# One language-model block in one kernel: router probabilities turned by TensorE and written to DRAM as whole rows, with the row transfers ordered ahead of the transposes and the counting moved up to a step later

## The chip, the cores and the metric

The kernel runs on one core of a Trainium2 chip, as one program. The metric is the device time in microseconds (us). The core has five engines with a queue of instructions each: TensorE (PE in the profile), VectorE (DVE), ScalarE (ACT), GpSimd (POOL) and SyncE (SP), which here only starts DMA transfers. An engine works through its own queue in order; engines wait for each other, and for DMA transfers, by semaphores.

## The reference

Eight sequences of 256 tokens with 192 channels pass through three parts. The first embeds the tokens and runs one attention head and an MLP, each with a norm over the whole sequence. The second is a causal attention with 12 heads of 16 channels. The third, which the change touches, is a routed feed-forward part: four experts, each of which takes the 128 tokens of a sequence with the highest probability for it.

```
h = tok(x)                                   # embed, one-head attention, MLP
h = h + attn(layernorm(h))                   # causal, 12 heads
x = layernorm(h)                             # input of the routed part
probs = softmax(x @ w_router.T)              # (8, 256, 4)
gate, idx = top_k(swapaxes(probs, 1, 2), 128)   # per sequence and expert: 128 of 256 tokens
y = layernorm(x) * gamma1 + beta1
# expert e sees the first 24, 48, 96, 192 channels of its tokens
h1 = sum over experts of chosen * (mask_e(y) @ w1.T + b1)
x_mlp, qkv = h1[..., :768], h1[..., 768:]
y2 = concat(gelu(x_mlp), attention_12_heads(qkv))
z = sum over experts of chosen * gate * mask_e(y2 @ w2.T + b2)
out = h + x + z[..., :192] + z[..., 192:]
```

Which tokens an expert takes is found by counting: a token is chosen if fewer than 128 of the sequence's 256 tokens have a higher probability for that expert (ties go by position).

## The kernel before

The tokens of a sequence lie in two halves of 128 partitions. The work is a pipeline over the eight sequences in three loops: the token loop (0 to 146 us), the causal loop and the feed-forward (FFN) loop. In a step of a loop each engine's program works on several sequences at different stages: `new` (first products, first scores, maxima), `mid` (second scores, exponentials, values, normalisation) and `back` (projection, norm, router). The order on each engine is written out by hand, by the functions `causal_step` and `ffn_step` of that engine.

Steps are counted here as VectorE's program counts them: step j of the causal loop has sequence j as `new` (j = 0 to 7). Step 8 already has sequence 0 of the FFN loop as `new`, step 9 its sequence 1, and so on to step 15. In VectorE's queue the mark of a step is L1077 in `split_queries`, the first work on the products of its `new` sequence. TensorE makes these products (`front_product`) from xT, the transposed input. Sync's `transpose_x` (L441 to L446) brings xT by two DMA transposes from XS, which GpSimd's `stage` or, in the FFN loop, `stage_masked` (L365) has written. So XS for a step's products has to be done in the step before.

The route of the probabilities, by `ROUTE_GROUPS` (sequences 0; 1, 2; 3, 4; 5, 6; 7):

- At the end of a step VectorE starts the softmax of a group (`choice_start`), ScalarE makes the exponentials (`choice_exp`, L796), and VectorE writes the probabilities PR at the start of the next step (`choice_probs`, L1137 to L1146), in steps 3, 5, 7, 9 and 10.
- Each token lies on a partition of its own in PR. The counting needs all 256 probabilities of an expert along the free dimension, on every partition. `rows_to_dram` (L448 to L453) writes them to a DRAM tensor, one DMA for each sequence and half, with elements of 4 bytes. `rows_to_all` (L455 to L460) reads a sequence's 1024 values back, to all 128 partitions (512 KB), into ROWS. There is one ROWS buffer, so it waits until the sequence before has been counted (`ranked`).
- VectorE counts (`rank`, L1148 to L1161): for each expert and half one instruction at L1158, which compares and sums. Eight of them make a sequence. Sequence 0 is counted in steps 4 and 5 and sequence 1 in steps 6 and 7 (two instructions before L1077 and two behind `first_heads`, L1094); sequence n from 2 on in step n + 6, behind L1094 and behind the first maximum.
- GpSimd's `conclude` (L352 to L363, its first instruction is L356) turns the counts of sequence n into masks; it is the first part of `stage_masked(n)`, which runs in step n + 7 or before, and whose last instruction is L343.

Sync's queue holds all the transposes, row transfers and stores in one order. In the causal loop the rows of a group are written behind the transposes of sequence 4 or 6, and read back directly behind; in the FFN loop they stand behind `transpose_x` and `store` of the same turn (L483 to L486). `rows_to_all` waits for the writes of its own group alone, not for others that have been started ahead of it.

Of the kernel before, what the change touches and what calls it, by code (L numbers as in the profile page):

```python
# [26 lines left out]
ALU = mybir.AluOpType  # L27
# [3 lines left out]
P = 128  # L31
# [45 lines left out]
def build(nc, d):  # L77
    with ExitStack() as ctx:
# [150 lines left out]
        ROWS = w1c_raw[:, 0:TOKENS * EXPERTS].rearrange("p (e t) -> p e t", e=EXPERTS)  # L229
        rows_dram = nc.dram_tensor("route_rows", (SEQS, EXPERTS, HALVES, P), F32).ap()  # L230
# [8 lines left out]
        ld_ln, ld_rows, ld_w2 = sem("ld_ln"), sem("ld_rows"), sem("ld_w2")  # L239
# [47 lines left out]
        rows_out, rows_made, ranked, routed, concluded = sem("rows_out"), sem("rows_made"), sem("ranked"), sem("routed"), sem("concluded")  # L287
# [64 lines left out]
        def conclude(eng, on, n):  # L352

            chosen = own[:, 0, :, 0:EXPERTS]
            eng.wait_ge(ranked, n + 1)
            on.tensor_scalar(chosen, RANK[n % 2][:], CAP - 0.5, None, ALU.is_lt).then_inc(concluded, 1)  # L356
            on.tensor_scalar(own[:, 1, :, 0:EXPERTS], PR[:, :, n, :], 1 / UP, None, ALU.mult).then_inc(concluded, 1)
            eng.wait_ge(concluded, 4 * n + 2)
            on.tensor_tensor(own[:, 1, :, 0:EXPERTS], own[:, 1, :, 0:EXPERTS], chosen, ALU.mult).then_inc(concluded, 1)
            eng.wait_ge(concluded, 4 * n + 3)  # L360
            on.tensor_tensor(both[:, :, :, 0:EXPERTS], own[:, :, :, 0:EXPERTS], own[:, :, :, 1:EXPERTS + 1], ALU.add).then_inc(concluded, 1)
            eng.wait_ge(concluded, 4 * n + 4)
            on.tensor_tensor(MG[:, :, :, n, :], both[:, :, :, 0:EXPERTS], both[:, :, :, 2:EXPERTS + 2], ALU.add).then_inc(routed, 1)  # L363

        def stage_masked(eng, on, n, s):  # L365
# [8 lines left out]
            eng.wait_ge(routed, n + 1)  # L374
# [43 lines left out]
        def _(sp):  # L418
# [14 lines left out]
            sp.dma_start(wproj[:], d["wproj"]).then_inc(ld_rows, 16)  # L433
            sp.dma_start(wrout[:], d["wrout"]).then_inc(ld_rows, 16)
            sp.dma_start(gamma[:, 0, :], d["gamma"].partition_broadcast(P)).then_inc(ld_rows, 16)
            sp.dma_start(beta[:, 0, :], d["beta"].partition_broadcast(P)).then_inc(ld_rows, 16)
# [1362 lines left out]
```

## Time and profile before

| | us |
|---|---|
| median of 3 runs (lowest, highest) | 539.16 (537.8, 539.61) |
| the profiled execution, its own time | 541.46 |
| its span, from the first to the last instruction | 539.5 |
| PE busy in the span | 423.8 |
| DVE busy | 336.8 |
| ACT busy | 261.6 |
| POOL busy | 231.1 |
| mean granted TensorE clock, as a share of full speed | 0.908 |

The page of the profile gives each engine's busy time, the chain of work that ended last, and the costliest groups of instructions with the idle time just before them and what ended it. The trace answers more closely: the timeline of one engine, the waits of all engines, the windows of a stretch. A wait is put down to the releaser that came last by the profile; "issue" and "remote" are waits for which the trace names none. In row names, `ln1b<-w1c_raw` and the like at L1158 are the counting (ROWS lies in `w1c_raw`, the compared bits go to unused tiles), `route_rows` is the DRAM tensor, `SPq` is Sync's queue.

### The profile page before, as it was taken

What the parts mean: (1) busy time and instruction counts of PE and PEld (TensorE: products, weight loads), DVE (VectorE), ACT (ScalarE), POOL (GpSimd) and SP (SyncE); (2) the same over time, 40 slices, a digit from 0 to 9 for tenths busy, and PEclk for the clock granted to TensorE, in tenths of its full rate; (3) what the DMA queues carried; (4) which work ended last, traced back from release to release, by engine and by line L of the source; (5) the groups of instructions that cost most, each with busy time, mean ns of one, the idle gap of its engine ahead of it and who ended that gap; (6) DMA issues with size and microseconds to landing.
All of it is one profiled execution on the core that took longest, in us unless ns stands there. A gap on an engine that the chain in (4) does not pass through costs nothing.

```text
span 539.5 us, 10781 instructions
## 1 busy us (share of the span) xinstructions
PE 423.8 (79%) x4112; PEld 314.5 (58%) x4112; DVE 336.8 (62%) x774; ACT 261.6 (48%) x405; POOL 231.1 (43%) x391
## 2 busy tenths in 40 slices
PE   0998888864678899299659864977788999999895
PEld 0877776753545666265537532836474775867564
DVE  5017587688566688279358837667758777754601
ACT  0112555553234744336525451384746659477570
POOL 3713155455506236156324835153665163521423
PEclk9999799996679999789969995789899999999978
DMA  4942000000000111110111032002123021020000
GB/s 169 387 161 103 1 1 1 0 19 0 19 2 2 21 22 21 39 21 2 21 40 21 11 25 83 3 2 28 34 34 100 2 75 21 16 35 16 1 16 30
DMA packets 33332, 21.68 MB, mean 40 GB/s; under 512 B 26914, under 2 KB 31108, under 8 KB 32644
## 3 DMA queue, kind: packets, MB, share of 16 engines
q1 hardware_dynamic: 32516, 19.45, 14.0%
q0 software_dynamic: 768, 1.57, 0.8%
q8 instruction: 32, 0.52, 0.5%
q14 instruction: 16, 0.13, 0.1%
HBM read 15.21 MB, written 1.61 MB: 31 GB/s over the span
## 4 chain that ended last, share of the span: by engine, by line
PE 30%; DVE 10%; issue 8%; DMA 8%; ACT 7%; POOL 6%; SPq 3%; another core or an unknown queue 1%; POOLq 0%; DVEq 0%; ACTq 0%
PE PS L1285 24%; DMA w1c_raw<-route_rows 4%; DMA route_rows<-PR 3%; PE PS L1444 3%; ACT PT L774 3%; SPq L446 2%; DVE QS L1103 2%; PE PS L1519 2%; PE PS L1315 2%; DVE QS L1068 1%; ACT QT L765 1%; POOL PT L601 1%; DVE pos L1158 1%; SPq L453 1%; ACT QS L753 1%
## 5 line engine op out<-in xcount | busy, mean ns | idle before, releaser
L1103 DVE TENSOR_REDUCE QS<-PS 128x4 f16<-128x1024 f32 (+2 forms) x88 | 100.5, 1177 | 32.8 <-PE PS L1285 31.5
L774 ACT ACTIVATE PT<-PS 128x1024 f32<-128x1024 f32 (+1 forms) x88 | 84.6, 996 | 23.9 <-PE PS L1285 23.9
L1285 PE MATMUL PS<-QT 64*128 64x256 f16 (+1 forms) x768 | 64.9, 268 | 23.8 <-DVE QS L1103 12.7
L1444 PE MATMUL PS<-ident,QS 128*128 128x128 f16 x576 | 41.9, 232 | 34.2 <-DVE QS L1068 29.0
L1285 PEld LDWEIGHTS PS<-QT 64*128 64x128 f16 x768 | 24.9, 95 | 62.2 <-issue 22.8
L1444 PEld LDWEIGHTS PS<-ident,QS 128*128 128x128 f16 x576 | 37.2, 105 | 38.7 <-issue 27.4
L524 POOL TENSOR_TENSOR rstd<-rv,half_neg 128x2 f32<-128x2 f32 x24 | 18.1, 756 | 85.5 <-DVE rv L986 85.0
L1285 PE MATMUL PS<-PT,VA 128*32 128x256 f32 (+1 forms) x768 | 51.6, 374 | 3.4 <-POOL PT L601 3.4
L643 POOL TENSOR_TENSOR fold<-H,fold 128x512 f16<-128x512 f32 x24 | 27.5, 1177 | 54.8 <-ACT H L873 54.8
L601 POOL TENSOR_SCALAR_AFFINE_SELECT PT<-PT 128x1536 f32<-128x1536 f32 x16 | 24.9, 1556 | 38.9 <-ACT PT L774 33.6
L791 ACT COPY OT<-PS 96x512 f32<-96x512 f32 x16 | 9.3, 581 | 66.2 <-PE PS L1315 66.2
L671 ACT COPY PT<-PS 97x512 f32<-97x512 f32 x24 | 14.0, 585 | 46.0 <-PE PS L1315 35.9
L1285 PE MATMUL PS<-xT,w 128*128 128x256 f16 (+1 forms) x240 | 32.3, 292 | 1.8 <-ACT PT L774 1.8
L765 ACT COPY QT<-PS 128x1024 f16<-128x1024 f16 x16 | 16.2, 1012 | 35.2 <-PE PS L1444 29.1
L1158 DVE SCALAR_TENSOR_TENSOR ln1b<-w1c_raw,PR,ln1w 128x256 bf16<-128x256 f32 x24 | 11.2, 510 | 35.0 <-DMA w1c_raw<-route_rows 25.4
L1285 PEld LDWEIGHTS PS<-PT,VA 128*32 128x32 f32 x768 | 19.7, 112 | 22.5 <-issue 16.4
L1285 PE MATMUL PS<-PT 128*128 128x192 f32 (+2 forms) x128 | 28.6, 369 | 4.1 <-DVE PT L1026 3.9
L1285 PEld LDWEIGHTS PS<-xT,w 128*128 128x128 f16 (+1 forms) x240 | 23.6, 104 | 10.2 <-ACT PT L774 3.9
L780 ACT COPY OR<-PS 128x768 f32<-128x768 f32 x16 | 12.7, 791 | 34.0 <-PE PS L1285 34.0
L1094 DVE COPY QT<-PS 128x1024 f16<-128x1024 f16 x32 | 20.8, 684 | 10.6 <-PE PS L1444 10.4
L1285 PEld LDWEIGHTS PS<-PT 128*128 128x128 f32 (+2 forms) x128 | 23.1, 198 | 6.5 <-DVE PT L1026 4.9
L1285 PE MATMUL PS<-wqkv,xT 128*128 128x192 f16 x240 | 26.4, 271 | 0.0
(156 smaller groups left out, 939.7 us busy)
## 6 DMA issues: line engine op xcount, KB each, us to landing
w1c_raw<-route_rows SPq DMA_DIRECT2D x8, 512.0 KB, 4.8
fold<-in_fold_l SPq DMA_DIRECT2D x2, 1158.0 KB, 5.6
H<-in_w SPq DMA_DIRECT2D x1, 1536.0 KB, 15.5
out<-h SPq DMA_DIRECT2D x8, 192.0 KB, 2.1
fold<-in_w SPq DMA_DIRECT2D x1, 1344.0 KB, 5.8
fold<-in_fold_r SPq DMA_DIRECT2D x1, 1152.0 KB
w1c_raw<-in_w SPq DMA_DIRECT2D x1, 672.0 KB, 15.4
PT<-in_wqkv SPq DMA_DIRECT2D x1, 576.0 KB, 13.3
```

Source lines behind the costliest of these rows:

```text
L524: nc.gpsimd.tensor_tensor(out, var, half_neg[:, 0:var.shape[1]], ALU.pow).then_inc(sig_out.sem, 1)
L601: nc.gpsimd.affine_select(out=v, in_=v, compare_op=ALU.is_ge, fill=zero, base=0, pattern=[[0, HEADS], [1, P]], channel_multiplier=-1).then ...
L643: nc.gpsimd.tensor_tensor(hidl[s][:, ks], hidf[:, ks], hidh[s][:, ks], ALU.subtract).then_inc(S["hl"].sem, 1)
L671: nc.scalar.copy(dst, src).then_inc(made.sem, 1)
L765: nc.scalar.copy(QT[s][:, 8:, :].rearrange("p a b -> p (a b)"), bank(2).bitcast(F16)).then_inc(S["kTs"].sem, 1)
L774: nc.scalar.activation(dst, pair_view(6 - 2 * (k % 2), nh // 2, w), ACT.Exp, scale=SCALE).then_inc(S["exp"].sem, 1)
L780: nc.scalar.copy(OR[s][:].rearrange("p a b -> p (a b)"), bank(4, 2)[:, 0:GROUPS * TOKENS]).then_inc(S["or"].sem, 1)
L1094: nc.vector.tensor_copy(QT[s][:, 4 * g:4 * g + 4, :].rearrange("p a b -> p (a b)"), bank(g).bitcast(F16)).then_inc(S["qTs"].sem, 1)
L1103: nc.vector.tensor_reduce(dst, pair_view(2 * (k % 2), nh // 2, w), AX.X, ALU.max, negate=True).then_inc(S["max"].sem, 1)
L1158: k = nc.vector.scalar_tensor_tensor(above[e * HALVES + h], ROWS[:, e], PR[:, h, n, e:e + 1], tie[:, h], ALU.subtract, ALU.is_gt, accum_ou ...
L1285: return nc.tensor.matmul(out, l, r, start=start, stop=stop, skip_group_check=free)
L1444: i = nc.tensor.transpose(dst[:, j * TOKENS + h * P:j * TOKENS + (h + 1) * P], QS[s][:, h, 2 * b:2 * b + 2, :].rearrange("p a b -> p (a b) ...
```

## The change

The probabilities of a group are now turned by TensorE. `choice_rows` makes two transposes into PSUM bank 0, so that a partition holds one sequence and expert with all 256 tokens (4 or 8 partitions for a group of one or two sequences). ScalarE's `choice_copy` copies that to RW in SBUF, and Sync writes RW to DRAM with one DMA of 4 or 8 rows of 1 KB for each group. TensorE waits for the copy before `front_T` writes bank 0 again.

In Sync's queue the row transfers stand ahead of the transposes of their turn, and those of sequences 1 to 7 are read back one turn later. `rows_to_all` waits for its own group's one write. The counting of sequence 0 begins behind `first_heads` of step 4 and ends early in step 6; sequence 1 is counted in steps 7 and 8, sequence n from 2 on in step n + 7. Two semaphores are merged into others: `ld_rows` into `ld_ln` (whoever waited for four loads, or for the other four, now waits for eight) and `concluded` into `routed`.

```diff
             def rows_to_dram(g):
                 a, b = ROUTE_GROUPS[g]
-                sp.wait_ge(probs_made, g + 1)
-                for n in range(a, b):
-                    for h in range(HALVES):
-                        sp.dma_start(rows_dram[n, :, h].rearrange("e p -> p e"), PR[:, h, n, :], allow_slow_non_contiguous=True).then_inc(rows_out, 16)
+                sp.wait_ge(rows_copied, g + 1)
+                sp.dma_start(rows_dram[a:b].rearrange("n e h p -> (n e) (h p)"), RW[0:(b - a) * EXPERTS]).then_inc(rows_out, 16)
...
-                sp.wait_ge(rows_out, 16 * HALVES * [b for a, b in ROUTE_GROUPS if a <= n < b][0])
+                sp.wait_ge(rows_out, 16 * (1 + [a <= n < b for a, b in ROUTE_GROUPS].index(True)))
...
             for n in range(SEQS):
-                transpose_x(B_, b_x_landed, n, n % 2, B_["v"], B_["v"].freed(n))
                 if n == 4:
                     rows_to_dram(0)
                     rows_to_all(0)
                 if n == 6:
                     rows_to_dram(1)
+                if n == 7:
                     rows_to_all(1)
+                transpose_x(B_, b_x_landed, n, n % 2, B_["v"], B_["v"].freed(n))
...
             for n in range(SEQS):
+                if n in (0, 2, 3):
+                    rows_to_dram((2, None, 3, 4)[n])
+                if 1 <= n < SEQS - 1:
+                    rows_to_all(n + 1)
                 if n < 2:
                     transpose_x(C_, c_x_landed, n, n, B_["v"], B_["v"].done(SEQS - 2 + n))
...
                     store(n - 4, n % 2)
-                if n in (0, 2, 3):
-                    rows_to_dram((2, None, 3, 4)[n])
-                if n + 2 < SEQS:
-                    rows_to_all(n + 2)
...
-                    pool.wait_ge(ld_ln, 64)
+                    pool.wait_ge(ld_ln, 8 * 16)
...
+            def choice_copy(g):
+                a, b = ROUTE_GROUPS[g]
+                act.wait_ge(rows_turned, g + 1)
+                if g:
+                    act.wait_ge(rows_out, 16 * g)
+                nc.scalar.copy(RW[0:(b - a) * EXPERTS], bank(0)[0:(b - a) * EXPERTS, 0:TOKENS]).then_inc(rows_copied, 1)
...
                 for g in groups_at(1, j):
                     choice_probs(g)
-                if 4 <= j <= 7:
-                    rank((j - 4) // 2, 2 * (j % 2))
+                if j in (5, 6, 7, 8):
+                    rank(*((0, 1), (0, 3), (1, 0), (1, 2))[j - 5])
...
+                if j in (4, 5, 7, 8):
+                    rank(*((0, 0), (0, 2), None, (1, 1), (1, 3))[j - 4])
+                if 9 <= j <= SEQS + 6:
+                    rank(j - 7, 0)
+                    rank(j - 7, 1)
...
+            def choice_rows(g):
+                a, b = ROUTE_GROUPS[g]
+                pe.wait_ge(probs_made, g + 1)
+                for h in range(HALVES):
+                    i = nc.tensor.transpose(bank(0)[0:(b - a) * EXPERTS, h * P:(h + 1) * P], PR[:, h, a:b].rearrange("p a b -> p (a b)"), ident[:])
+                i.then_inc(rows_turned, 1)
...
                     mid_s2(B_, CAUSAL2, *mid, (3,))
+                for g in groups_at(1, j):
+                    pe.wait_ge(rows_copied, g + 1)
                 if new:
                     front_T(S, *new)
```

Sync's queue around the transposes of sequence 4, whose products open step 4. Before:

```order
L446 DMA_TRANSPOSE xT0<-XS0 128x4x128 [waits b_v,b_xc]
L446 DMA_TRANSPOSE xT0<-XS0 128x4x128
L453 DMA route_rows<-PR 128x4x1 [waits probs_made]
L453 DMA route_rows<-PR 128x4x1
L460 DMA w1c_raw<-route_rows 128x1024 [waits rows_out]
```

And now:

```order
L452 DMA route_rows<-RW 4x256 [waits rows_copied]
L459 DMA w1c_raw<-route_rows 128x1024 [waits rows_out]
L447 DMA_TRANSPOSE xT0<-XS0 128x4x128 [waits b_v,b_xc]
L447 DMA_TRANSPOSE xT0<-XS0 128x4x128
L447 DMA_TRANSPOSE xT1<-XS1 128x4x128 [waits b_v,b_xc]
```

The write and the read of the rows have moved from behind the two transposes to ahead of them, and the write is one DMA of four rows.

TensorE's queue in step 3, from the products of sequence 3 to `front_T`, as it is now (L1547 is `choice_rows`, L1455 is `front_T`):

```order
L1296 MATMUL PS<-wqkv,xT1 128x192 x19
L1547 MATMUL PS<-ident,PR 4x128 [waits probs_made]
L1547 MATMUL PS<-ident,PR 4x128
L1296 MATMUL PS<-QT0 128x256 [waits b_exp]
L1296 MATMUL PS<-QT0 128x256 x3
L1296 MATMUL PS<-wqkv,xT1 128x192 [waits b_h2]
L1296 MATMUL PS<-wqkv,xT1 128x192 x9
L1296 MATMUL PS<-QT0 128x128 [waits b_exp]
L1296 MATMUL PS<-QT0 128x128 x7
L1455 MATMUL PS<-ident16,QS1 128x128 [waits b_lo,b_hi,rows_copied]
```

The two turning instructions and one more semaphore at `front_T` are new; all else stands as before.

VectorE's queue in step 8, from `first_heads` (L1094) to the maxima (L1103). Before:

```order
L1094 COPY QT0<-PS 128x1024 [waits c_qkT,b_s2]
L1094 COPY QT0<-PS 128x1024 [waits c_qkT]
L1158 SCALAR_TENSOR_TENSOR ln1b,RANK0<-w1c_raw,PR,ln1w 128x256 [waits ranked,routed,rows_made,tiles_set]
L1158 SCALAR_TENSOR_TENSOR ln1b,RANK0<-w1c_raw,PR,ln1w 128x256 x2
L1158 SCALAR_TENSOR_TENSOR ln1w,RANK0<-w1c_raw,PR,ln1w 128x256
L1103 TENSOR_REDUCE QS0<-PS 128x2x2 [waits c_s1]
```

And now:

```order
L1105 COPY QT0<-PS 128x1024 [waits c_qkT,b_s2]
L1105 COPY QT0<-PS 128x1024 [waits c_qkT]
L1169 SCALAR_TENSOR_TENSOR pos,RANK1<-w1c_raw,PR,ln1w 128x256
L1169 SCALAR_TENSOR_TENSOR w1c_raw,RANK1<-w1c_raw,PR,ln1w 128x256
L1114 TENSOR_REDUCE QS0<-PS 128x2x2 [waits c_s1] x6
```

The counting of sequence 2, with its wait for `rows_made`, has left step 8 for step 9; the end of sequence 1's counting stands in its place, without a wait for rows.

## Rows read from the trace of the kernel before

**Rows 1.** Page, part 4: the chain that ended last, by line
```profile
PE PS L1285 24%; DMA w1c_raw<-route_rows 4%; DMA route_rows<-PR 3%; PE PS L1444 3%; ACT PT L774 3%; SPq L446 2%; DVE QS L1103 2%; PE PS L1519 2%; PE PS L1315 2%; DVE QS L1068 1%; ACT QT L765 1%; POOL PT L601 1%; DVE pos L1158 1%; SPq L453 1%; ACT QS L753 1%
```

**Rows 2.** Waits: engine and line, releaser: us in total, times, longest
```profile
DVE ln1b L1158 <- DMA w1c_raw<-route_rows: 25.4, 3, 10.5
...
DVE ln1b L1158 <- issue: 9.7, 2, 7.1
...
ACT QT L765 <- remote: 5.3, 2, 3.0
```

**Rows 3.** Chain that ended last, in order of time: start, us, what
```profile
208.74 1.19 SPq L446
...
213.07 8.47 DMA route_rows<-PR
221.56 4.93 DMA w1c_raw<-route_rows
...
259.89 9.29 DMA route_rows<-PR
...
298.44 0.98 ACT X L705 x2
```

**Rows 4.** Windows from one step's L1077 to the next's; columns in the engines' order
```profile
182.29:199.65 17.36, 16.61 (x205) 11.23 (x203) 14.78 (x35) 9.71 (x16) 7.95 (x13) 1.00 0.08 17
199.65:227.40 27.75, 18.97 (x234) 12.89 (x231) 14.78 (x31) 14.11 (x22) 11.53 (x17) 0.91 0.17 30
227.40:246.34 18.94, 15.97 (x180) 11.22 (x180) 15.71 (x45) 7.18 (x12) 8.67 (x14) 0.87 0.08 16
246.34:273.87 27.53, 18.26 (x227) 12.30 (x224) 15.25 (x39) 13.51 (x22) 11.56 (x16) 0.93 0.15 30
273.87:293.16 19.29, 16.53 (x180) 11.36 (x180) 15.62 (x43) 7.19 (x12) 8.68 (x14) 0.83 0.08 16
313.15:345.69 32.54, 20.66 (x186) 14.62 (x185) 20.38 (x51) 8.51 (x15) 13.32 (x25) 0.69 0.21 42
371.16:397.58 26.42, 20.88 (x231) 14.86 (x230) 17.57 (x35) 14.80 (x22) 14.90 (x35) 0.94 0.16 31
397.58:422.93 25.35, 21.29 (x248) 15.38 (x248) 17.86 (x35) 14.96 (x21) 11.52 (x27) 1.00 0.25 61
422.93:444.84 21.91, 20.76 (x248) 15.35 (x248) 16.35 (x34) 14.97 (x21) 9.94 (x23) 1.00 0.17 48
```

**Rows 5.** Timeline of PE: start, us, line, operation, [idle before and releaser]
```profile
202.14 1.50 PE L1444 MATMUL PS<-ident,QS 128*128 128x128 f16 x24
...
229.75 2.72 PE L1444 MATMUL PS<-ident,QS 128*128 128x128 f16 x24 [10.36 <-DVE QS L1068]
...
312.11 1.84 PE L1285 MATMUL PS<-w,xT 128*128 128x192 f16 x20 [2.41 <-DMA xT<-XS]
```

**Rows 6.** Timeline of DVE: the last count of step 12
```profile
432.63 0.48 DVE L1158 SCALAR_TENSOR_TENSOR w1c_raw<-w1c_raw,PR,ln1w 128x256 bf16<-128x256 f32 x1
```

**Rows 7.** Timeline of POOL: the first norm, and three times `conclude`
```profile
44.19 2.31 POOL L560 TENSOR_TENSOR PT<-PT,ln1w 128x384 f32<-128x384 f32 x1 [0.59 <-DVE PT L971]
...
303.37 0.26 POOL L356 TENSOR_SCALAR own<-RANK 128x8 f32<-128x8 f32 x1
...
325.64 0.25 POOL L356 TENSOR_SCALAR own<-RANK 128x8 f32<-128x8 f32 x1
...
437.23 0.25 POOL L356 TENSOR_SCALAR own<-RANK 128x8 f32<-128x8 f32 x1
```

**Rows 8.** Timeline of ACT in step 11
```profile
402.36 0.49 ACT L760 ACTIVATE VA<-PS 128x384 f32<-128x384 f32 x1 [1.50 <-remote]
```

**Rows 9.** Timeline of Sync's queue: the last of the eight first loads
```profile
19.14 0.43 SPq L436 DMA_DIRECT2D beta<-in_beta  x1
```

**Rows 10.** DMA issues by line: KB each, median us to landing
```profile
out<-h SPq DMA_DIRECT2D x8, 192.0 KB, 2.1
...
beta<-in_beta SPq DMA_DIRECT2D x1, 96.0 KB, 13.7
```

More of the change, by code:

```diff
@@ L238, in build @@
         ld_idx, ld_pos, ld_const, ld_fold = sem("ld_idx"), sem("ld_pos"), sem("ld_const"), sem("ld_fold")
-        ld_ln, ld_rows, ld_w2 = sem("ld_ln"), sem("ld_rows"), sem("ld_w2")
+        ld_ln, ld_w2 = sem("ld_ln"), sem("ld_w2")
         ld_w1 = sem("ld_w1")
@@ L286, in build @@
         sub_made, exp_made, probs_made = sem("sub_made"), sem("exp_made"), sem("probs_made")
-        rows_out, rows_made, ranked, routed, concluded = sem("rows_out"), sem("rows_made"), sem("ranked"), sem("routed"), sem("concluded")
+        rows_turned, rows_copied, rows_out, rows_made, ranked, routed = sem("rows_turned"), sem("rows_copied"), sem("rows_out"), sem("rows_made"), sem("ranked"), sem("routed")
         def groups_at(offset, j):
@@ L355, in conclude @@
             eng.wait_ge(ranked, n + 1)
[L356 to L362, printed above, removed]
+            on.tensor_scalar(chosen, RANK[n % 2][:], CAP - 0.5, None, ALU.is_lt).then_inc(routed, 1)
+            on.tensor_scalar(own[:, 1, :, 0:EXPERTS], PR[:, :, n, :], 1 / UP, None, ALU.mult).then_inc(routed, 1)
+            eng.wait_ge(routed, 5 * n + 2)
+            on.tensor_tensor(own[:, 1, :, 0:EXPERTS], own[:, 1, :, 0:EXPERTS], chosen, ALU.mult).then_inc(routed, 1)
+            eng.wait_ge(routed, 5 * n + 3)
+            on.tensor_tensor(both[:, :, :, 0:EXPERTS], own[:, :, :, 0:EXPERTS], own[:, :, :, 1:EXPERTS + 1], ALU.add).then_inc(routed, 1)
+            eng.wait_ge(routed, 5 * n + 4)
             on.tensor_tensor(MG[:, :, :, n, :], both[:, :, :, 0:EXPERTS], both[:, :, :, 2:EXPERTS + 2], ALU.add).then_inc(routed, 1)
@@ L432, in _ @@
             sp.dma_start(wqkv_raw, d["wqkv"]).then_inc(ld_w2, 16)
[L433 to L436, printed above, removed]
+            sp.dma_start(wproj[:], d["wproj"]).then_inc(ld_ln, 16)
+            sp.dma_start(wrout[:], d["wrout"]).then_inc(ld_ln, 16)
+            sp.dma_start(gamma[:, 0, :], d["gamma"].partition_broadcast(P)).then_inc(ld_ln, 16)
+            sp.dma_start(beta[:, 0, :], d["beta"].partition_broadcast(P)).then_inc(ld_ln, 16)
             sp.dma_start(w1c_raw[:], d["w1"][:, 2]).then_inc(ld_w1, 16)
@@ L643, in ffn_step @@
                         nc.gpsimd.tensor_tensor(hidl[s][:, ks], hidf[:, ks], hidh[s][:, ks], ALU.subtract).then_inc(S["hl"].sem, 1)
-            pool.wait_ge(ld_rows, 4 * 16)
+            pool.wait_ge(ld_ln, 8 * 16)
             def ties():
@@ L814, in causal_step @@
                     front_qk(S, *new)
+                for g in groups_at(2, i):
+                    choice_copy(g)
                 if mid:
@@ L848, in ffn_step @@
                     front_qk(S, *new)
+                for g in groups_at(2, SEQS + i):
+                    choice_copy(g)
                 if mid:
@@ L1155, in rank @@
                     if n >= 2:
[L1156 removed]
+                        dve.wait_ge(routed, 5 * (n - 1))
                 for h in range(HALVES):
@@ L1428, in first_products @@
             def first_products():
-                pe.wait_ge(ld_rows, 4 * 16)
+                pe.wait_ge(ld_ln, 8 * 16)
                 pe.wait_ge(dve_consts, 15)
@@ L1553, in causal_step @@
                     front_product(S, *new, *W, 1)
+                for g in groups_at(1, j):
+                    choice_rows(g)
                 if mid:
@@ L1562, in causal_step @@
                     mid_s2(B_, CAUSAL2, *mid, (3,))
+                for g in groups_at(1, j):
+                    pe.wait_ge(rows_copied, g + 1)
                 if new:
@@ L1660, in ffn_step @@
                     front_product(S, *new, *W, 1)
+                for g in groups_at(1, SEQS + j):
+                    choice_rows(g)
                 if tail:
@@ L1667, in ffn_step @@
                     mid_s2(S, FULL, *mid, (2,))
+                for g in groups_at(1, SEQS + j):
+                    pe.wait_ge(rows_copied, g + 1)
                 if new:
```

15 lines of the change are left out of this document (5 added, 10 removed).

## The prediction

> **What bounds the kernel now.** I read the chain that ended last, by line, first. Beside TensorE's products the reader is to see two DMA entries that are no load of data: the broadcast of the rows (w1c_raw<-route_rows, 4%) and the write ahead of it (route_rows<-PR, 3%), with Sync's transposes L446 at 2% [rows 1]. Next come the waits of all engines: VectorE's counting at L1158 waits 25.4 us in three stalls for the broadcast and 9.7 us in two for which no releaser is named, 35.1 us in all [rows 2]. Before L1158 VectorE can only be waiting for rows, tie tiles and counts that it made itself, so I take the 9.7 us for late rows as well. The chain in order of time shows why they are late: Sync starts the transposes of sequence 4 at 208.74, although the probabilities are written before L1077 of step 3 (199.65); only then come the write of the rows (213.07, 8.47 us) and the broadcast (221.56, 4.93 us) [rows 3]. Last I read the windows from one L1077 to the next [rows 4]. Step 2 has no counting and takes 17.36 us, steps 3 and 5, which end in a wait for rows, 27.75 and 27.53; step 8 takes 32.54; steps 10 and 11 take 26.42 and 25.35 where step 12, undisturbed, takes 21.91. VectorE holds up all engines there: its counts stand in its queue ahead of the work that feeds TensorE.
>
> **The waits that go.** After the change the probabilities are turned in step 3 behind the products and copied by about 202; the write is issued then. Its cost is not in the trace. The nearest rows are a store of 192 KB, 2.1 us [rows 10], and the write as it is, up to 9.29 us [rows 3]. I take 2.1, since both stores write whole runs. Then the rows stand on all partitions at 202 + 2.1 + 4.9 and the time of two issues, about 210. The first count now comes behind `first_heads` of step 4, some 4 us after L1077, and L1077 can be at 199.65 + 17.36 = 217.0. Even at 9.29 us the rows would land near 217, and Sync, held until 212, would start the transposes 3 us later than now, just in time for products that begin at 216. So this wait goes at either end of the range. The same holds of the later groups, whose rows have most of a step between landing and use. What is late next is the wait that step 2 already has, for TensorE's products.
>
> - Step 3: 27.75 - 17.36 = 10.4 us. Step 5: 27.53 - 17.36 = 10.2 us.
> - Steps 4 and 6 begin with a slow TensorE: `front_T` took 2.72 us behind an idle 10.36 us, against 1.50 us in step 3 [rows 5], and the granted clock in these windows is 0.87 and 0.83 of full speed (part of the time at 1.2 GHz instead of 2.4), against 1.00 in step 2 [rows 4]. Without the idle stretch 1.2 us go in each, 2.4 us; what is left (17.7 and 18.1) is step 2's length and a few short instructions.
> - Step 8: its count of sequence 2, which waited longest among the unnamed (7.1) [rows 2], leaves the step. Late next are the transposes of FFN sequence 1. GpSimd's `conclude` stood at 325.64; of ScalarE's two waits for "remote", 5.3 us, the longer one of 3.0 belongs to step 10 and the other, 2.3, lies ahead of this `conclude` [rows 2], so I put it at 323.4. In step 7 the way from `conclude` (303.37) over XS and the transposes to the first product (312.11) took 8.74 us [rows 5, 7], and from that product to L1077 it is 313.15 - 312.11 = 1.04. So the next L1077 comes at 323.4 + 8.7 + 1.0 = 333.1, not at 345.69: 12.5 us.
> - Step 10: what it needs more than step 12 is two activations L705, 0.98 us [rows 3], so 22.9 instead of 26.42: 3.5 us. Step 11: 25.35 - 21.91 = 3.4 us [rows 4].
>
> Together 10.4 + 10.2 + 2.4 + 12.5 + 3.5 + 3.4 = 42.4 us. Steps 7 and 9 I leave as they are.
>
> **What is added.** In five steps TensorE makes two small transposes and ScalarE one copy of 256 columns, ahead of exponentials that TensorE waits for. Neither is in the trace. ScalarE's copies are bounded above by L760 with 384 columns, 0.49 us [rows 8], below by nothing; 24 fp16 transposes take 1.50 us, so two cost 0.1, and no more than 0.5 as fp32 [rows 5]. At worst 1.0 in each step, 5 us; at best all is hidden under the wait of `front_T` for VectorE's halves of the keys. I take 0.35 a step, 1.8 us, nearer to the copy alone, since the turning stands where TensorE mostly waits for VectorE. Behind the new waits of TensorE for `probs_made` and `rows_copied` stand all its products, but the probabilities are written before L1077 of the same step, which itself precedes the halves that `front_T` needs.
>
> **What is moved at no cost.** The number of counts is the same, eight a sequence. In steps 12 and 13 eight counts lie inside 21.91 us, so that they cost nothing in steps 9 to 14 either. The copies' waits for earlier writes are a step old. The merged `ld_ln` makes GpSimd's first norm wait for `beta` too: issued at 19.14, landed 13.7 us later near 33 [rows 9, 10], while the norm starts at 44.19 [rows 7]: 11 us of cover. Merging `concluded` takes no instruction away.
>
> The counts a step later do move something: `conclude` of sequence n now has to follow the counts of its own step. In step 12 the last count ends at 432.63 + 0.48 = 433.1 [rows 6]; with 8.74 to the product and 1.04 to L1077 that is 442.9, against L1077 at 444.84 [rows 4]. So it fits with 1.9 us to spare. GpSimd now stands at 437.23 only because its queue had other work ahead [rows 7]; that work moves behind `conclude`, and its users (the second product of the FFN, the stores) stand in the next step. On Sync the broadcast for the next sequence starts with the same counts and is 4.93 us long, so it is over when XS is done, 4.9 us after them.
>
> **Sum.** 42.4 - 1.8 = 40.6 us. The profiled execution took 541.46 (span 539.5), so it becomes 500.9; the median of the runs is 2.3 us lower, 539.16, and becomes 498.6.
>
> **A rule against part of it.** ScalarE's stalls without a releaser (5.3 us in two, and 1.50 in step 11) [rows 2, 8] all fall where row writes and a broadcast are in flight, and I let them go with the long writes. The Trainium skill (DMA: Bandwidth & Descriptors, Queues, rings and completion order) says that each DMA engine takes turns between its queue rows, a packet at a time. By that, a load on a queue of its own is not stuck behind Sync's writes, and these stalls could have another cause and stay; no row here shows what they waited for. That is the second rival.
>
> **Rivals.**
> 1. The forecast: the waits go and nothing takes their place. 498.6, of its own accord 493 to 504 (copies free or at 5 us; up to 4 us more if step 9, 25 us long, shrinks as well). Chance 0.70.
> 2. ScalarE's unnamed stalls stay: 5.3 + 1.5 = 6.8 us come back [rows 2, 8], 505.4. For it: no releaser. Against: none in step 12, which has a broadcast but no row writes. Chance 0.13.
> 3. The spare 1.9 us in the FFN steps is not enough: the transposes run behind the broadcast instead of after it and land up to 4.9 us later, 3.0 us a step over the spare, in steps 11 to 14: 12 us, 510.6. Chance 0.09.
> 4. The change doesn't bring the rows in time in the FFN loop: steps 8, 10 and 11 keep their length and only the first two stalls and their cold starts go: 10.4 + 10.2 + 2.4 - 1.8 = 21.2, so 518. For it: the two unnamed waits. Chance 0.04.
> 5. Slower: with counts and `conclude` in one step, TensorE waits for xT in each of steps 9 to 14, long enough that the clock falls too, as it did in step 8 (0.69 [rows 4]). At the price of the first two stalls (10.3 us a step) that is 6 x 10.3 = 62 us, 560. It decides from 40.6 / 6 = 6.8 us a step, that is transposes 8.7 us later than worked out, nearly twice the longest delay in rival 3. Against: the transposes' way is measured in step 7, with the same instructions. Chance 0.03.
>
> No change has 0.01: it would take a loss of just 40 us. A measurement of this kernel tells a difference from about 0.3%, 1.6 us. So faster 0.96, same 0.01, slower 0.03. The range reaches from 492 (the forecast with a little more than I count) to 512, past rivals 2 and 3; beyond it lie rivals 4 and 5 and the edges, under 2 in 10.
>
> **What would show it.** In the profile after: no wait of the counting line for w1c_raw over a microsecond; the chain without route_rows; each row write landing in 2 to 3 us, at the price of one issue; steps 3 and 5 at 17 to 18 us, `front_T` at 1.5 us in steps 4 and 6, step 8 at 20 to 21, steps 10 and 11 near 23 and 22. Rival 2 would show as ScalarE's waits for "remote" at the same places, rival 3 as TensorE idle before the FFN products behind xT<-XS in each step from 11 on, and steps over 22.5 us there. The forecast is wrong if step 12 grows, or if a wait of the counting for rows is left.

## The result, and the profile after

The changed kernel takes 502.67 us (median of 10 runs, 500.92 to 504.56), the kernel before 538.50 (10 runs, 536.31 to 543.26): a ratio of 0.9325, 95% interval 0.9294 to 0.9356. Here and below a ratio is taken from fast executions alone; one that is over 1.5% above the fastest of its kernel counts as slow. The forecast was 498.6, with a range from 492 to 512. The profiled execution took 506.76, its span is 504.8.

The chain that ended last, by line (part 4 of the page of the kernel after), answers to [rows 1]:

```profile
PE PS L1296 30%; ACT PT L774 4%; PE PS L1455 3%; PE PS L1530 2%; PE PS L1326 2%; DMA xT<-XS 1%; ACT QT L765 1%; ACT QS L753 1%; DVE QS L1079 1%; POOL PT L601 1%; DVE QT L1105 1%; DVE bsr L989 1%; POOL X L350 1%; SPq L447 1%; DVE ON L1128 1%
```

Write and broadcast of the rows (3% and 4%) have left it; TensorE's products have 30% instead of 24%. New are the transposes xT<-XS and GpSimd's work ahead of them.

The waits of the kernel after (engine and line, releaser: us in total, times, longest), against [rows 2]:

```profile
POOL own L357 <- DVE w1c_raw L1169: 47.4, 4, 13.1
...
PEld PS L1296 <- DMA xT<-XS: 6.5, 3, 3.1
```

No wait of the counting line (now L1169) for rows is left, and none for "remote" on ScalarE. GpSimd now waits for the counts, in `conclude`: 47.4 us in steps 11 to 14. They cost nothing that can be seen, since steps 11, 13 and 14 are as long as step 12 was before (21.91). TensorE waits three times for the transposes.

The steps, by windows from one L1088 to the next (span of time; length, busy us of PE, PEld, DVE, ACT, POOL, granted clock, DMA share, GB/s), against [rows 4]. The first line is step 3:

```profile
204.19:221.78 17.59, 16.77 (x207) 11.38 (x205) 14.20 (x28) 10.40 (x18) 9.92 (x16) 1.00 0.22 47
221.78:240.86 19.08, 17.35 (x212) 11.86 (x210) 17.47 (x41) 11.06 (x18) 10.52 (x15) 1.00 0.08 16
240.86:258.26 17.40, 16.20 (x200) 10.79 (x198) 15.45 (x38) 9.84 (x18) 10.54 (x15) 1.00 0.08 16
258.26:276.28 18.02, 17.27 (x213) 11.89 (x211) 15.59 (x37) 11.12 (x18) 9.95 (x15) 1.00 0.16 46
276.28:297.06 20.78, 17.02 (x198) 11.36 (x196) 15.41 (x39) 10.58 (x18) 13.10 (x25) 0.94 0.07 15
297.06:319.91 22.85, 17.38 (x186) 11.82 (x186) 17.39 (x40) 8.73 (x15) 12.54 (x25) 0.87 0.12 36
319.91:344.76 24.85, 20.16 (x229) 13.70 (x228) 18.52 (x50) 18.06 (x29) 12.19 (x24) 0.96 0.12 34
344.76:366.73 21.97, 20.26 (x240) 14.87 (x240) 17.00 (x36) 15.48 (x24) 10.50 (x22) 1.00 0.13 37
366.73:388.64 21.91, 20.72 (x246) 15.25 (x243) 16.35 (x35) 14.88 (x21) 9.89 (x22) 1.00 0.15 46
```

From L1088 of step 1 to the end of the span the kernel after takes 335.1 us, the kernel before 374.4: 39.3 us less. But step 1 begins at 169.69 instead of 165.14, so that the two spans differ by 34.7 only. The 4.55 us lie in the token loop. There the two kernels do the same work, but the granted clock of one stretch differs (windows of the kernel before first, then of the kernel after; columns as above):

```profile
80.00:120.00 40.00, 32.40 (x175) 27.35 (x173) 31.33 (x87) 22.82 (x43) 20.68 (x33) 0.96 0.02 3
```

```profile
80.00:120.00 40.00, 36.14 (x174) 31.11 (x174) 28.50 (x82) 20.23 (x37) 19.14 (x30) 0.83 0.00 1
```

TensorE is busy 3.7 us longer over as many instructions, since it ran at the lower of its two levels (1.2 GHz instead of 2.4) for more of the time.

Sync's queue in step 3 (start, us, line, operation), against [rows 3]; in the second fence the turning's two lines with the durations in ns (least, median, largest) and who waited for the copy:

```profile
206.15 0.28 SPq L452 DMA_DIRECT2D route_rows<-RW  x1
207.41 0.33 SPq L459 DMA_DIRECT2D w1c_raw<-route_rows  x1
213.43 20.25 SPq L447 DMA_TRANSPOSE xT<-XS  x4
```

```profile
L1547 PE MATMUL PS<-ident,PR x10: 270/272/273, 204.8 to 345.4; 128*8 128x128 f32 x6, 128*4 128x128 f32 x4
...
L803 ACT COPY RW<-PS x5: 344/345/346, 205.8 to 346.2; 8x256 f32<-8x256 f32 x3, 4x256 f32<-4x256 f32 x2
...
  PEld PS L1455: 1.2, 2
```

The write of whole rows takes 1.26 us from its issue to that of the broadcast, where the old one took 8.47 to land; the broadcast is issued six microseconds ahead of the transposes. The copy of 0.345 us was waited for twice, 1.2 us together.

### The profile page after: what moved, and what is told of

It reads as the page before. It is cut to its first block, busy times and chain, and to the rows that moved or that the text cites. A ratio compares the mean times of both kernels' runs of the same rounds, so it can differ in the third digit from the quotient of the medians.

```text
span 504.8 us, 10799 instructions
## 1 busy us (share of the span) xinstructions
PE 423.6 (84%) x4122; PEld 314.5 (62%) x4122; DVE 336.8 (67%) x774; ACT 262.5 (52%) x410; POOL 230.4 (46%) x391
## 4 chain that ended last, share of the span: by engine, by line
PE 36%; ACT 9%; issue 8%; DVE 7%; POOL 6%; DMA 1%; SPq 1%; POOLq 0%; DVEq 0%; ACTq 0%
PE PS L1296 30%; ACT PT L774 4%; PE PS L1455 3%; PE PS L1530 2%; PE PS L1326 2%; DMA xT<-XS 1%; ACT QT L765 1%; ACT QS L753 1%; DVE QS L1079 1%; POOL PT L601 1%; DVE QT L1105 1%; DVE bsr L989 1%; POOL X L350 1%; SPq L447 1%; DVE ON L1128 1%
## 5 line engine op out<-in xcount | busy, mean ns | idle before, releaser
L1296 PE MATMUL PS<-PT,VA 128*32 128x256 f32 (+1 forms) x768 | 49.4, 360 | 3.0 <-POOL PT L601 2.8
L1455 PE MATMUL PS<-ident,QS 128*128 128x128 f16 x576 | 39.3, 225 | 12.3 <-DVE QS L1079 8.8
L1455 PEld LDWEIGHTS PS<-ident,QS 128*128 128x128 f16 x576 | 34.8, 101 | 16.4 <-ACT QS L753 7.4
L1296 PE MATMUL PS<-xT,w 128*128 128x256 f16 (+1 forms) x240 | 30.1, 279 | 2.1 <-ACT PT L774 2.1
L1296 PE MATMUL PS<-w,xT 128*128 128x192 f16 (+1 forms) x240 | 26.5, 268 | 5.8 <-DMA xT<-XS 5.8
L1296 PEld LDWEIGHTS PS<-xT,w 128*128 128x128 f16 (+1 forms) x240 | 22.5, 99 | 9.2 <-ACT PT L774 4.1
L1296 PEld LDWEIGHTS PS<-w,xT 128*128 128x128 f16 (+1 forms) x240 | 22.2, 106 | 9.0 <-DMA xT<-XS 6.5
L1296 PE MATMUL PS<-fold 128*97 128x192 f32 (+1 forms) x72 | 15.4, 376 | 12.5 <-DMA fold<-in_fold_l 12.5
```

The source lines that it names most:

```text
L1296: return nc.tensor.matmul(out, l, r, start=start, stop=stop, skip_group_check=free)
L1455: i = nc.tensor.transpose(dst[:, j * TOKENS + h * P:j * TOKENS + (h + 1) * P], QS[s][:, h, 2 * b:2 * b + 2, :].rearrange("p a b -> p (a b) ...
```

## The experiments

By step, in us (a dash: the step is as after the change, within 0.4 us; cuts in the code below are marked `...`, and of an edit only its main lines are shown):

| step | before | after | e2 turn only | e3 ahead only | e4 later only | e10 spare writes | e12 spare on ScalarE | e9 |
|---|---|---|---|---|---|---|---|---|
| 3 | 27.75 | 17.59 | 18.96 | 19.37 | - | 28.05 | 20.36 | - |
| 4 | 18.94 | 19.08 | 17.74 | - | 25.83 | 20.08 | - | 17.97 |
| 5 | 27.53 | 17.40 | - | 23.13 | - | 27.26 | 22.25 | - |
| 8 | 32.54 | 22.85 | 24.62 | 27.91 | 23.43 | 33.18 | 20.45 | 19.80 |
| 9 | 25.47 | 24.85 | 23.44 | 30.07 | - | - | - | - |
| 10 | 26.42 | 21.97 | - | 28.00 | 23.32 | 30.85 | - | - |

**e1, the merged semaphores alone.** Edit of the kernel before:

```
-            sp.dma_start(beta[:, 0, :], ...).then_inc(ld_rows, 16)
+            sp.dma_start(beta[:, 0, :], ...).then_inc(ld_ln, 16)
-            eng.wait_ge(concluded, 4 * n + 2)
+            eng.wait_ge(routed, 5 * n + 2)
```

> The kernel before with the merged semaphores alone (ld_ln with eight loads, routed with the conclusions) and the unused tile RW. After the change the first step's L1088 came at 169.69 us, before it (L1077) at 165.14: 4.5 us lost in the token loop, which the change does not touch but for the merge. Theory (the merge costs nothing; the 4.5 us are where the clock's low stretches happened to fall): 538.5 within 2 us, and the start of the first step anywhere between 164 and 171 without a link to the merge. Rival (the merge delays the loads' users or their code): about 542 to 543, and the first step's mark at 169 to 170.

Measured: 539.65, ratio 0.9972 (0.9942 to 1.0001); step 1 begins at 163.86. The merge costs nothing that can be measured.

**e2, e3, e4, each of the three parts alone** (all with the merged semaphores). e2 keeps the turning, the copy and the write from RW, and has Sync's order and the counts of before. e3 has the old writes, in the new order; e4 the old writes in the old order, with the counts later:

```
 e3             for n in range(SEQS):
+                if n == 4:
+                    rows_to_dram(0); rows_to_all(0)
                 transpose_x(B_, b_x_landed, n, ...)
 e4
-                if 4 <= j <= 7:
-                    rank((j - 4) // 2, 2 * (j % 2))
+                if j in (5, 6, 7, 8):
+                    rank(*((0, 1), (0, 3), (1, 0), (1, 2))[j - 5])
```

> Only the turning by TensorE and the whole-row writes; Sync's order and the place of the counts are as before. Theory A (each of the three parts by itself takes most of the waits, so that their gains overlap): a write takes 1.3 us from issue to landing instead of 8.5 to 9.3, rows come 7.2 to 8 us earlier, the waits of 10 us in steps 3 and 5 shrink to 2.5 to 3, those of the FFN steps (7.1, 4.5, 2.6) go: about 508 to 510. Theory B (the order of Sync's queue is what counts, since the write starts behind the transposes whatever its length): 518 or more, with waits of over 6 us left in steps 4 and 5.

> Only Sync's order: row writes (elements of 4 bytes, as before) ahead of the transposes; counts as before. Theory A: the rows of sequence 0 land near 200 + 9.3 + 4.9 = 214, ahead of L1077 of step 4 at 217, so steps 3 and 5 come to 17.4 to 18.5 us; in the FFN loop the write of sequences 3 and 4 no longer stands behind the transposes: 505 to 509. Theory B: the 9 us writes in front of the transposes hold these up, TensorE waits for xT<-XS instead of VectorE for rows: 515 to 525.

> Only the counts stand later; slow writes behind the transposes as before. Theory A: rows of sequence 0 come at 226.5, the first count now wants them near 221, so 5 to 6 us of wait stay in step 4 and none for sequence 1, whose first count moves by over a step; the FFN waits go, since every sequence gains a whole step: 504 to 507. Theory B (a count a step later makes conclude late in the FFN loop as long as the slow writes stand ahead of the broadcast on Sync): transposes late in steps 8 to 11, 512 or more.

Measured, against 540.99 of the kernel before in the same job: e2 501.79 (ratio 0.9264, 0.9202 to 0.9326), e3 524.68 (0.9679, 0.9609 to 0.9750), e4 512.61 (0.9471, 0.9405 to 0.9536). The turning alone gives the whole gain, and more than theory A of e2 said: a wait of 1.5 us stays in step 3, and step 4 is shorter in return. Not only the write is shorter there but the broadcast as well, 3.40 us against 4.93 [rows 3]. In the chain of e2:

```profile
211.04 2.83 DMA route_rows<-RW
213.89 3.40 DMA w1c_raw<-route_rows
```

e3 and e4 come out 16 and 6 us above theory A, and both times lie where their theories B put them; but the reason that B gave did not come. TensorE has no wait for xT in steps 2 to 11 of e3, and in e4 such waits come to 4.8 us, less than the 5.8 of the kernel after. What e3 keeps is waits of VectorE's count in steps 9 and 10, unnamed like the 9.7 us of the kernel before [rows 2]. Beside that, with the old writes, other engines stall without a named releaser. VectorE's count in e3, TensorE's waits in steps 2 to 9 of e3, and VectorE's wait for the rows in e4, 5.0 us as expected:

```profile
DVE ln1b L1167 <- issue: 11.1, 2, 6.1
```

```profile
PE PS L1294 <- DVE QS L1112: 11.2, 9, 3.2
PE PS L1294 <- issue: 4.4, 6, 2.1
```

```profile
DVE ln1b L1166 <- DMA w1c_raw<-route_rows: 5.0, 1, 5.0
```

In e2, and in the kernel after, no unnamed wait of TensorE's products in these steps is longer than 0.2 us.

**e5 and e6, the change without the later counts, and without the new order.** e5 takes back the lines of e4, e6 those of e3.

> The change without the later counts: turning, whole rows and Sync's new order; counts as in the kernel before. The run with the turning alone took 501.8 against 502.7 for the whole change, so each further part should add nothing. Theory (short writes alone end the waits; order and later counts only trade a few tenths): 500 to 503, steps 3 and 5 at 17.4 to 18.3, step 4 near 17.7 as with the turning alone, since its first count stands ahead of the mark again. Rival (the later counts are needed in the FFN steps once Sync's order is changed): 505 or more, with a wait of the counting line for w1c_raw in steps 8 to 11.

> The change without Sync's new order: turning, whole rows and later counts; row writes behind the transposes. Theory (the order is worth nothing once a write lands in 1.3 us): 501 to 503.5, no wait of the counting line over a microsecond, step 4 near 19 as after the change. Rival (the order is what gave the rows their spare time): 505 or more.

Measured: e5 507.11 over six executions, 504.28 over the four that its ratio is taken from, 0.9268 (0.9193 to 0.9343); e6 502.66, 0.9210 (0.9141 to 0.9280); the kernel after in the same job (e8) 502.92, 0.9237 (0.9184 to 0.9290). The three intervals overlap, but they leave room for differences of some 4 us. The single profiles are closer: from the mark of step 1 to the end e2 takes 336.55 us, e6 336.47, the kernel after 335.11 and, once more, 336.40. So once writes are short, nothing of the order and the later counts can be measured; the profiles allow for a microsecond or two. e5 lies above what was expected by either median, and it missed in step 4 too: 19.08 us and not 17.7, though its counts stand where they stood before.

**e8, the kernel after once more.**

> The kernel after once more, unchanged. Theory (the 4.5 us by which its first step began late in the profile, 169.69 instead of 165.14, were a matter of where the clock's low stretches fell in that execution): the first mark now comes at 163 to 167, the time is 501 to 504. Rival (something in the changed program makes the token loop longer): 169 to 170 again.

Its first L1088, in VectorE's timeline:

```profile
165.00 1.02 DVE L1088 TENSOR_SCALAR QS<-PS 128x384 f16<-128x384 f32 x2
```

So the late start was an accident of that one execution, not a cost of the change: from the mark on it takes 336.4 us, and the span is 501.4. The ratio of this same kernel is 0.9237 here and 0.9325 above, two intervals that do not meet: the kernel before took 545.94 us in this job and 538.50 in the other. So ratios of different jobs don't tell apart kernels that differ by 1%.

**e10 and e12, the old writes once more, unread.** In e10 the kernel of e2 also issues the sixteen old writes, behind each write of whole rows; in e12 ScalarE issues them, in the kernel after, behind its copy:

```
 e10             sp.dma_start(rows_dram[a:b]..., RW[0:(b - a) * EXPERTS]).then_inc(rows_out, 16)
+                for n in range(a, b):
+                    for h in range(HALVES):
+                        sp.dma_start(spare_dram[n, :, h].rearrange("e p -> p e"), PR[:, h, n, :], ...)
 e12             nc.scalar.copy(RW[0:(b - a) * EXPERTS], ...).then_inc(rows_copied, 1)
+                (the same two loops, with act.dma_start)
```

> The kernel with the turning alone (e2), and behind each write of whole rows the sixteen old writes of 4-byte elements once more, to a DRAM tensor that nobody reads; nothing waits for them but the end of the program. So they are only in flight, as before, while the broadcast, transposes and ScalarE's work run. Theory (they slow what runs beside them: the broadcast, 3.8 us there against 4.8 before, and ScalarE, whose waits without a named releaser were gone in every kernel without them): broadcasts of 5 to 12 us, waits for remote of 1 to 3 us each back on ScalarE or VectorE, 506 to 515. Rival (2 KB cost nothing beside other work; all of the gain is in not waiting for their landing): no such waits, 502 to 504, which is Sync's four more issues, 2 us, in part hidden.

> The kernel after, with the sixteen old writes of 4-byte elements once more as in e10, unread and waited for only at the end, but issued by ScalarE right behind its copy of the turned rows, and so by another engine's queue than the broadcast, which Sync issues about 1.3 us after the row write. With the writes ahead of it on Sync's queue the broadcast took 11.9 us in the median (12.48 in step 3) instead of 3.8 and all of the gain was gone (541.95). Theory Q (the broadcast stands behind them because both go through one issuing engine's queue): on ScalarE's queue they leave it alone, 3.5 to 5 us; the time is 503 to 512, for ScalarE's own 0.5 us an issue, 8 us in all, partly hidden. Theory E (the many small elements keep the DMA engines themselves busy, whatever queue they come by): the broadcast still takes 9 to 13 us, lands near 218 in step 3 and later ones late as well, 515 to 535; the waits for remote come back in either.

Measured: e10 541.95, ratio 1.0017 (0.9982 to 1.0052); e12 510.57, 0.9455 (0.9423 to 0.9487). In e10 all of the gain is gone, though nothing waits for these writes before the program's end: the loss is larger than its theory allowed (506 to 515). The chain of e10 in order of time (start, us, what) shows where:

```profile
212.56 2.85 DMA route_rows<-RW
215.43 12.48 DMA w1c_raw<-route_rows
...
263.73 11.54 DMA w1c_raw<-route_rows
```

The broadcast stands behind the spare writes on Sync's queue and takes nearly as long as write and broadcast together took before (8.47 + 4.93); with the same rows at hand it took 3.40 in e2. VectorE's waits are those of the kernel before again, and one of ScalarE's is back [rows 2]:

```profile
DVE ln1b L1173 <- DMA w1c_raw<-route_rows: 27.2, 3, 10.6
...
DVE ln1b L1173 <- issue: 7.3, 1, 7.3
...
ACT QT L769 <- remote: 2.2, 1, 2.2
```

e12, Sync's queue in step 3, the writes' own queue (packets, MB), and TensorE in step 5:

```profile
202.63 0.28 SPq L453 DMA_DIRECT2D route_rows<-RW  x1
211.00 0.33 SPq L460 DMA_DIRECT2D w1c_raw<-route_rows  x1
```

```profile
q10 hardware_dynamic: 8448, 0.03, 0.8%
```

```profile
251.16 0.61 PE L1301 MATMUL PS<-maskb,identb 128*128 128x512 bf16 x2 [1.41 <-issue]
```

The time lies where theory Q put it, but its reason isn't shown. The broadcast takes 3.8 us in the median; but in step 3 it isn't beside the spare writes at all, since the row write ahead of it, 4 KB on Sync's own queue, now takes 8.37 us to the broadcast's start, against 1.26. So another queue did not keep this small transfer clear of the writes. The rows still stand in time (no wait of the counting line); what e12 loses, it loses in steps 3, 5 and 7 (20.36, 22.25, 22.36). TensorE stalls without a named releaser there, once in each, 4.5 us together, and the granted clock falls to 0.92 in step 5 and 0.85 in step 7; ScalarE also spends its issues. What each of these is worth was not separated. How a broadcast that is in flight beside such writes fares on another queue stays open.

**e11, the copy made three times.**

```
+                for k in range(2):
+                    nc.scalar.copy(RWX[0:(b - a) * EXPERTS, k], bank(0)[0:(b - a) * EXPERTS, 0:TOKENS])
                 nc.scalar.copy(RW[0:(b - a) * EXPERTS], ...).then_inc(rows_copied, 1)
```

> The kernel after, with each copy of the turned rows made three times on ScalarE (two more to a tile that nobody reads). Theory of the forecast (a copy costs 0.35 us a step in full, 1.8 us in five steps): two more take 3.4 us, about 506 against 502.7, each of steps 3, 5, 7, 9 and 10 longer by 0.7. Rival (the copy lies beside TensorE's wait for VectorE's halves; only what reaches front_T costs): less than 1.5 us, and steps 3 and 5 as they are.

Measured: 501.13, ratio 0.9289 (0.9241 to 0.9337). The whole can't be told from the kernel after. By steps, 3, 5 and 10 are longer (18.01, 18.62, 22.46: 0.42, 1.22 and 0.49 us), 7 and 9, which end in TensorE's wait for xT, are not. Both theories hold in part: two copies more cost 0.4 to 1.2 us in three of the five steps, 2.1 us together, and nothing seen in the other two.

**e7 and e9, further.** e7 puts GpSimd's `stage_masked` ahead of the residual sum and the affine passes; e9 adds to e7 two counts placed anew (of both only the first place is shown):

```
 e7              if entry:
+                    stage_masked(pool, nc.gpsimd, *entry)
                 if back:
                     residual(*back)
                 if last:
                     affine_rows(*last)
-                if entry:
-                    stage_masked(pool, nc.gpsimd, *entry)
 e9
+                for n, e in {4: [(0, 0)], 5: [(0, 1)], 6: [(0, 3)], 7: [(1, 0)], 8: [(1, 2), (1, 3)]}.get(j, []):
+                    rank(n, e)          # ahead of the step's mark
```

> The kernel after, with one change on GpSimd: in the steps that have both, stage_masked (conclude, regions, halves) goes ahead of the residual sum (fold, 0.96 us) and the two affine passes (0.96 and 0.99 us), 3 us in all. Theory (steps 7, 8 and 9 end in TensorE's wait for xT, 2.5 to 3.1 us each, and the way to xT runs through GpSimd): these steps, 20.78, 22.85 and 24.85 after the change, lose 2.3 to 3 us each, the time comes to 494 to 497. Rival (GpSimd's order is hidden; the queries' products have another wait right behind, VectorE's counts or ScalarE's rows): 501 to 503.

> The kernel of the GpSimd order (e7), with two counts placed anew on VectorE: the first of sequence 0 goes ahead of the mark of step 4, where VectorE idles 0.92 us for TensorE, the last of sequence 1 ahead of the mark of step 8, where it idles 1.0 us. Where they stood (behind first_heads) their second half took 1.75 us instead of 0.48, beside an affine select of GpSimd, on the way to the maxima that TensorE waits for; in step 8 TensorE then ran 14 us at a granted 0.63. Theory (the stalled count breaks TensorE's stream there and the clock falls behind it): step 4 comes from 19.08 to 17.4 to 17.8, step 8 from 22.56 to 18 to 19.5 with a granted clock of 1.00, the time to 493 to 496. Rival (some other VectorE instruction meets the affine select and stalls in the count's place, step 8 keeps its low stretch): steps 18 to 19 and 21.5 to 22.5, 498 to 500.

Measured: e7 499.01, ratio 0.9173 (0.9119 to 0.9228), 3.9 us less than e8 in the same job; e9 495.75, 0.9170 (0.9125 to 0.9215), the shortest time of all, though its ratio, in another job, is that of e7. e7 lies between its theories: step 7 falls to 17.40, but steps 8 and 9 stay (22.56, 24.95). TensorE no longer waits for xT in step 8, but from 299.70 on 14 us, the last 2.5 of them in step 9, run at a lower clock, behind 6 us in which it was busy for 3.68 (windows of e7, columns as above):

```profile
293.67:299.70 6.03, 3.68 (x59) 1.11 (x48) 6.03 (x9) 2.61 (x7) 4.95 (x15) 1.00 0.22 87
299.70:313.70 14.00, 12.62 (x80) 10.04 (x81) 9.47 (x23) 2.89 (x5) 5.49 (x10) 0.63 0.10 20
```

In e9 step 4 comes to 17.97 and step 8 to 19.80, both a little over what was expected; step 8's granted clock is 0.86, against 0.82 in e7, and not 1.00. That the stalled count is what slows step 8 isn't shown: in e11 and e12 the same count takes 1.75 us in step 8 as well, and the step is 20.51 and 20.45 us long, at a clock of 0.92.

## Why the prediction was right, and where its sum was off

- **Steps 3, 5 and 11**: 10.4, 10.2 and 3.4 us forecast, 10.16, 10.13 and 3.44 measured. In steps 3 and 5 VectorE's wait for rows, 10.5 us in each, was all that held them up. In step 11 its wait was 2.5 us, and ScalarE's unnamed one of 1.50 [rows 8] lay there too; e1, the old kernel but for the merge, took 24.00 us there and not 25.35, so the hit in step 11 is in part luck.
- **What the waits went for**: the forecast gave them to the three parts together. By e2 the turning alone is enough. A row write was put at 2.1 us; it took 1.26 in step 3, and 2.83 in e2, behind the transposes.
- **Steps 4 and 6**: `front_T` takes 1.50 us in both, as forecast. Step 6 gains its 1.27; step 4 does not (19.08, forecast 17.7). The term left out what the count behind `first_heads` meets once the step is not held up. VectorE's and GpSimd's timelines of the kernel after in step 4:

```profile
227.16 0.49 DVE L1169 SCALAR_TENSOR_TENSOR ln1b<-w1c_raw,PR,ln1w 128x256 bf16<-128x256 f32 x1
...
227.58 1.75 DVE L1169 SCALAR_TENSOR_TENSOR ln1b<-w1c_raw,PR,ln1w 128x256 bf16<-128x256 f32 x1
```

```profile
227.40 1.66 POOL L601 TENSOR_SCALAR_AFFINE_SELECT PT<-PT 128x1536 f32<-128x1536 f32 x1
```

  The second half of the count began inside GpSimd's affine select and ended 0.27 us behind it: 1.75 us instead of 0.48, on the way to the maxima that TensorE waits for. It is not the later place that does it: in e3 and e5 the counts stand as before, the one behind `first_heads` takes 1.75 us too, and step 4 is 19.08 us long. e9, which has no count there, gets 1.1 us back. The Trainium skill (SBUF — State Buffer, SBUF: two separate sides) says that VectorE and GpSimd share one port pair by an exclusive lock, and that a VectorE instruction with two inputs in SBUF waits there for a GpSimd one that reads SBUF. These rows agree with it.
- **Step 8** was the largest miss: 9.7 us gained of 12.5. The next bound was the one named, XS of FFN sequence 1 by way of GpSimd's `conclude`. In the chain of the kernel after, in order of time:

```profile
309.28 0.22 POOL own L357
...
315.73 2.49 DMA xT<-XS
318.27 4.05 PE PS L1296 x28
```

  `conclude` starts 12.2 us into the step, not 10.3 (323.4 - 313.15); from there to the product it is 9.0 us (forecast 8.74) and to the mark 1.64 (1.04): 1.9 + 0.3 + 0.6 = 2.8 us. But the way was not misjudged. In e8, the same kernel once more, `conclude` starts 10.41 us behind the mark of step 8 (292.77), as forecast; in e11 and e12, whose work in this step is the same, it is 10.40 and 10.41. What differs is TensorE's clock, from the products that open the step, here first in the kernel after and then in e8, and then e8's `conclude`:

```profile
295.24 3.38 PE L1296 MATMUL PS<-w,xT 128*128 128x192 f16 x20 [2.52 <-DMA xT<-XS]
```

```profile
291.73 1.84 PE L1296 MATMUL PS<-w,xT 128*128 128x192 f16 x20 [2.53 <-DMA xT<-XS]
...
303.18 0.25 POOL L357 TENSOR_SCALAR own<-RANK 128x8 f32<-128x8 f32 x1
```

  The granted clock is 0.50 of full speed in the first of these stretches (1.2 GHz) and 1.00 in the second (2.4 GHz), behind the same wait. Over all of step 8 it is 0.87 in the kernel after, with 22.85 us, 0.84 in e8, with 22.01, and 0.92 in e11 and e12, with 20.51 and 20.45. So the term left out is TensorE's clock: the forecast of 20.0 us was put together from rows of step 7, where it was 1.00, and at 0.92 the step came within 0.6 us of it. It also counts where in the step the low stretch lies: in e8 it comes behind `conclude`, and TensorE does not wait for xT. Why the clock falls here, and at another place in each execution, isn't shown. e7 takes three passes of GpSimd, 3 us, off the way to `conclude`, and with them TensorE's wait for xT, and step 8 hardly changes.
- **Step 10** gained 4.45 instead of 3.5: VectorE's wait for rows there was 4.43, and the 0.98 us kept for two activations cost nothing (21.97, against 21.91 in step 12 before). Step 9 gained 0.62 and step 7 lost 0.8; in e8 they take 25.48 and 20.00, as before the change, so neither is told from zero. Step 12 lost 0.28.
- **All steps** together gained 39.3, against 40.6. In part that is luck: from the mark of step 1 on, the profiles of e1 and e8 take 372.14 and 336.40, 35.7 us less. So the profiled pair had a long execution of the kernel before (2.2 us more than e1) and a short one of the kernel after (1.3 us less than e8).
- **The added work**, 1.8 us: it can't be told from the whole. The copies were waited for 1.2 us; two more copies in each of five steps took 2.1 us by e11, so one in each takes about half of that, an estimate.
- **What stayed at no cost**: the merge (e1) and the counts a step later (steps 13 and 14 are still 21.91).
- **The median** came out 4.1 us over the forecast, since the medians fell by 35.8 us and not by 40.6. That is what e1 and e8 show in the steps (35.7), so the forecast asked for some 5 us too much, and the profiled pair hides most of it. Over the 14 profiled executions the mark of step 1, behind the same work but for the merge, lies between 163.9 and 169.7.
- **Rival 2** is refuted: with the long writes ScalarE's unnamed stalls went, and e10 brings one of 2.2 us back with the writes. By the rule quoted for it (a DMA engine takes turns between queues, packet by packet) a transfer should be clear of the writes on another queue; e12 shows a small one that is not (8.37 us instead of 1.26). The same section of the Trainium skill (DMA: Bandwidth & Descriptors, Queues, rings and completion order) has a rule that fits: a transfer's semaphore increment lands only after every earlier write of that DMA engine, across its queues. **Rivals 3 to 5** did not come: steps 8, 10 and 11 did shrink, and steps 13 and 14 did not grow. Step 12 did, by 0.28 us, which the prediction had called a sign of being wrong. It is not rival 3: step 12 takes 22.20 us in e2 too, where the counts stand as before, and TensorE does not wait for xT there. Where the 0.28 us come from isn't shown.
- **One claim of the prediction is shown in part only**, and no term rests on it: that the waits go "at either end", with a write of 9.29 us as well. No run has the long writes with the new order and the later counts together. e3 has them with the new order: VectorE's wait for rows does go in steps 3 and 5, but these steps take 19.37 and 23.13 us, and the count waits 6.1 and 5.1 us in steps 9 and 10. I had asked only when the write lands, not what TensorE does meanwhile (a stall of 1.24 us in step 3, and one of 2.09 in step 5, where the granted clock falls to 0.85).

## What to carry to other kernels

A DMA of single 4-byte elements is to be priced by what is held up while it is in flight, not by who waits for it: here 2 KB writes that nobody waits for, ahead of a broadcast on its queue, cost as much as those that were waited for. Where three edits attack one wait, their gains overlap; price each alone before crediting them all. A VectorE instruction that comes to run at another time, by a move or because a wait ahead of it is gone, has to be looked up beside GpSimd's at its new time. And before a difference in one step is given a cause, the step should be read from a second profile of the same kernel: here step 8 differs by 0.8 us between two of them, and `conclude` in it by 1.8.

## What was not expected of the hardware

Sixteen writes of 2 KB, 512 elements each, made 8448 packets (528 each). In every kernel with such writes some engine stalls with no releaser in the trace, for up to 3.6 us at a time, but not the same engine in each. Stalls of a microsecond and more are ScalarE's in the kernel before, e1, e4 and e10; VectorE's, in copies that need no rows, in e1, e4 and e10; and TensorE's in the kernel before, e1, e3, e4 and e12. In the profiles without such writes (the kernel after twice, e2, e5 to e7, e9, e11) ScalarE has no such wait from step 1 to step 11, and none of TensorE is longer than 0.2 us. What the engines wait for then is not shown by any row.
